# One opening stage in place of two: modulation setup, first normalization and decay gates

### What does this kernel compute?

```python
mod = (silu(c) @ wmod).reshape(2, 6, 1, 256)          # for each of two layers
sa, ca, ga, sb, cb, gb = (mod[:, i] for i in range(6))
ga = (2 * (ga >= 0) - 1) * maximum(abs(ga), 0.25)      # gb likewise
h = layernorm(x) * (1 + ca) + sa                       # x: (2, 1024, 256)
ba = h @ W_ba                                          # 64 columns: b and a of 32 heads
beta = sigmoid(b)
g = -exp(A_log) * softplus(a + dt_bias)
G = cumsum(g) in each chunk
# then: delta rule attention on h, feed-forward, second attention, second feed-forward
```

### Which lines change?

The two functions become one, `opening_phase`, without a block's end between them. The rows are loaded in four parts and stand ahead of most of the weights; only the first 512 columns of the first layer's modulation are loaded and computed before the tiles start, the other columns after the last tile. Tiles are taken in pairs, unrolled and skewed over the engines: normalization and modulation run on ScalarE, which writes `sh.h` directly (the DMA of each tile is gone), GpSimd makes the scale and the shift, and the gate rows are computed and finished between the pairs. In the series of the decay gates, a product and a sum become one instruction per term, and the two loops over 16 heads become one instruction each. The diff, cut to its core:

```diff
-def setup_phase(nc, A, sh, sem):
+SERIES = 10
+ATANH = [1.0 / ((2 * k + 1) * 4 ** k) for k in range(SERIES)]
+
+
+def opening_phase(nc, A, sh, sem):
...
-            for layer in range(2):
-                sp.dma_start(wmod[:, layer], A[f"L{layer}_wmod"].rearrange("(k p) n -> p k n", p=P)).then_inc(ld_wmod, 16)
-
+            w0, w1 = (A[f"L{layer}_wmod"].rearrange("(k p) n -> p k n", p=P) for layer in range(2))
             for b in range(B):
-                sp.dma_start(sh.x[:, :, b], A["L0_attn_hidden_states"][b].rearrange("(c p) d -> p c d", p=P)).then_inc(ld_rest, 16)
-            sp.dma_start(sh.masks[:], A["masks"]).then_inc(ld_rest, 16)
...
+                for half_x in range(2):
+                    cs = slice(half_x * CH // 2, (half_x + 1) * CH // 2)
+                    sp.dma_start(sh.x[:, cs, b], A["L0_attn_hidden_states"][b].rearrange("(c p) d -> p c d", p=P)[:, cs]).then_inc(ld_x[2 * b + half_x], 16)
+                if b == 0:
+                    sp.dma_start(sh.masks[:], A["masks"]).then_inc(ld_masks, 16)
+                    sp.dma_start(wmod[:, 0, :, 0:2 * DIM], w0[:, :, 0:2 * DIM]).then_inc(ld_mod, 16)
+            sp.dma_start(w_ba[:], A["L0_attn_W_ba"].rearrange("(k p) n -> p k n", p=P)).then_inc(ld_ba, 16)
+            sp.dma_start(wmod[:, 0, :, 2 * DIM:], w0[:, :, 2 * DIM:]).then_inc(ld_wmod[0], 16)
+            sp.dma_start(wmod[:, 1], w1).then_inc(ld_wmod[1], 16)
+            sp.dma_start(alog[:].rearrange("p a b -> p (a b)"), A["alog"].to_broadcast([P, 2 * HK])).then_inc(ld_late, 16)
+            sp.dma_start(dtb[:].rearrange("p a b -> p (a b)"), A["dtb"].to_broadcast([P, 2 * HK])).then_inc(ld_late, 16)
+            sp.dma_start(mid_mask[:], A["mid_mask"]).then_inc(ld_late, 16)
+            sp.dma_start(sh.block_masks[:], A["block_masks"]).then_inc(ld_late, 16)
+            sp.wait_ge(mid_sb, 1)
+            sp.dma_start(sh.sums.rearrange("s (m t) -> (s m) t", m=M).rearrange("(j p) t -> p j t", p=P),
+                         g_turned[:].rearrange("p (j t) -> p j t", t=P)).then_inc(mid_out, 16)
+            sp.wait_ge(mid_out, 16)
 
...
+            def statistics(p):
+                q = p % 2
+                dve.wait_ge(ld_x[p // 2], 16)
+                for t in range(2):
+                    if p >= 2:
+                        dve.wait_ge(mv, 2 * (p - 2) + t + 1)
+                    dve.bn_stats(stats[q][t][:], rows(p, t)).then_inc(st, 1)
+                for t in range(2):
+                    wait_apart(dve, sh, st, 2 * p + t + 1)
+                    if p >= 2:
+                        dve.wait_ge(sft, p - 1)
+                    dve.bn_aggr(mean_var[q][:, t, :], stats[q][t][:]).then_inc(mv, 1)
...
+            def near_mods():
+
+                dve.wait_ge(near_ps, 1)
+                dve.tensor_copy(sh.mod[:, 0, 0], mods[:, 0, 0]).then_inc(near, 1)
+                dve.tensor_scalar(sh.mod[:, 0, 1], mods[:, 0, 1], 1.0, None, ALU.add).then_inc(near, 1)
...
+            def rest_mods():
+                dve.wait_ge(rest_ps, 1)
+                dve.tensor_copy(sh.mod[:, 0, 2:6], mods[:, 0, 2:6]).then_inc(rest, 1)
+                dve.tensor_copy(sh.mod[:, 1], mods[:, 1]).then_inc(rest, 1)
+                dve.wait_ge(rest, 2)
+                for layer, s in ((0, 4), (1, 1), (1, 4)):
+                    dve.tensor_scalar(sh.mod[:, layer, s], sh.mod[:, layer, s], 1.0, None, ALU.add).then_inc(one, 1)
+                dve.wait_ge(one, 3)
...
+            def gate_part(n):
+
...
+                dve.wait_ge(gps, n + 1)
...
+                dve.tensor_scalar(sign[q][:], gate_ps[n][:], 0.0, 2.0, ALU.is_ge, ALU.mult).then_inc(sgn, 1)
+                dve.tensor_copy(mag[q][:], gate_ps[n][:]).then_inc(sgn, 1)
...
             dve.wait_ge(c_s, 3)
+            statistics(0)
...
+            statistics(1)
...
+            near_mods()
+            for p in range(2, LN_PAIRS):
+                statistics(p)
             for n in range(4):
...
+                gate_part(n)
+
+            dve.wait_ge(ba_sb, LN_PAIRS)
...
+            spread = lambda w: w[:].unsqueeze(2).to_broadcast([P, HK, CH * B, RATIO])
+            a_part = ba[:, :, :, :, 1, :].rearrange("p h c b r -> p h (c b) r")
+
+            link(dve.tensor_tensor(hbr(w1), a_part, spread(dtb), ALU.add))
+            link(dve.scalar_tensor_tensor(w2, w1, -1.0, w1, ALU.mult, ALU.min))
+            dve.wait_ge(gneg, 1)
             link(dve.tensor_scalar(w0, w0, 1.0, None, ALU.add))
             link(dve.reciprocal(w0, w0))
             link(dve.tensor_scalar(G[:, :, 0:4], w0.rearrange("p (s m) -> p s m", m=M), 0.5, None, ALU.mult))
...
-            for kh in range(HK):
-                ins = dve.tensor_tensor(hbr(w1)[:, kh], ba[:, kh, :, :, 1, :].rearrange("p c b r -> p (c b) r"),
-                                        dtb[:, kh:kh + 1, :].to_broadcast([P, CH * B, RATIO]), ALU.add)
-            link(ins)
-
-            link(dve.scalar_tensor_tensor(w2, w1, -1.0, w1, ALU.mult, ALU.min))
-            dve.wait_ge(neg, 2)
...
-            link(dve.tensor_scalar(w3, w2, 2.0, None, ALU.add))
+            dve.wait_ge(gneg, 2)
+
+            link(dve.tensor_scalar(alog[:], alog[:], -1.0, None, ALU.mult))
+            link(dve.tensor_scalar(w3, w2, 0.5, 1.0, ALU.mult, ALU.add))
             link(dve.reciprocal(w3, w3))
             link(dve.tensor_tensor(w3, w3, w2, ALU.mult))
             link(dve.tensor_tensor(w2, w3, w3, ALU.mult))
-            link(dve.tensor_scalar(w0, w2, 1.0 / 19, 1.0 / 17, ALU.mult, ALU.add))
-            for d in (15, 13, 11, 9, 7, 5, 3, 1):
-                link(dve.tensor_tensor(w0, w0, w2, ALU.mult))
-                link(dve.tensor_scalar(w0, w0, 1.0 / d, None, ALU.add))
-            link(dve.tensor_tensor(w0, w0, w3, ALU.mult))
-            link(dve.tensor_scalar(w1, w1, 0.0, None, ALU.max))
-            link(dve.scalar_tensor_tensor(w0, w0, 2.0, w1, ALU.mult, ALU.add))
-
-            for kh in range(HK):
-                ins = dve.scalar_tensor_tensor(hbr(g_flat[:])[:, kh], hbr(w0)[:, kh], -1.0,
-                                               alog[:, kh:kh + 1, :].to_broadcast([P, CH * B, RATIO]), ALU.mult, ALU.mult)
-            link(ins)
+            link(dve.tensor_scalar(w0, w2, ATANH[SERIES - 1], None, ALU.mult))
+            for c in range(SERIES - 2, 0, -1):
+                link(dve.scalar_tensor_tensor(w0, w0, ATANH[c], w2, ALU.add, ALU.mult))
+            link(dve.scalar_tensor_tensor(w0, w0, ATANH[0], w3, ALU.add, ALU.mult))
+            link(dve.scalar_tensor_tensor(w0, w1, 0.0, w0, ALU.max, ALU.add))
+            link(dve.tensor_tensor(hbr(g_flat[:]), hbr(w0), spread(alog), ALU.mult))
+            rest_mods()
             dve.wait_ge(cum, 1)
-            dve.tensor_copy(g_mid[:], cum_ps[0][:]).then_inc(mid, 1)
-            link(dve.tensor_copy(G[:, :, 4:8], cum_ps[0][:].rearrange("p (s m) -> p s m", m=M)))
+            dve.tensor_copy(g_mid[:], gate_ps[0][:]).then_inc(mid, 1)
...
+            pool.wait_ge(consts, 5)
+            for p in range(LN_PAIRS):
+                q = p % 2
+                pool.wait_ge(mv, 2 * p + 2)
+                if p >= 2:
+                    pool.wait_ge(nrm, p - 1)
+                pool.tensor_tensor(rstd[q][:], mean_var[q][:, :, 1], sh.pw[:, 1:2].to_broadcast([P, 2]), ALU.add).then_inc(var, 1)
+                pool.tensor_tensor(shift[q][:], mean_var[q][:, :, 0], minus[:], ALU.mult).then_inc(neg, 1)
+                pool.wait_ge(var, p + 1)
+                pool.tensor_tensor(rstd[q][:], rstd[q][:], sh.pw[:, 0:1].to_broadcast([P, 2]), ALU.pow).then_inc(pw, 1)
+                pool.wait_ge(pw, p + 1)
+                pool.wait_ge(neg, p + 1)
+                pool.tensor_tensor(shift[q][:], shift[q][:], rstd[q][:], ALU.mult).then_inc(sft, 1)
...
+            def turn(p):
+                pe.wait_ge(nrm, p + 1)
+                if p >= 2:
+                    pe.wait_ge(ht, p - 1)
+                for k in range(KT):
+                    for t in range(2):
+                        mm = pe.transpose(tr_ps[p % 2][:, k * 256 + t * P:k * 256 + (t + 1) * P], normed[p % 2][:, t, k * P:(k + 1) * P], ident)
+                mm.then_inc(trn, 1)
...
+                pe.wait_ge(ht, p + 1)
+                if p == 0:
+                    pe.wait_ge(ld_ba, 16)
+                if p >= 1:
+                    pe.wait_ge(ba_sb, p)
+                for t in range(2):
+                    at = (chunk(p, t) * B + batch(p)) * P
+                    for k in range(KT):
+                        mm = pe.matmul(ba_ps[:, t * 4 * HK:(t + 1) * 4 * HK], sh.h[:, k, at:at + P], w_ba[:, k, :],
+                                       start=(k == 0), stop=(k == KT - 1))
+                mm.then_inc(ba_mm, 1)
...
+            def gate_rows(n):
+                layer, part = n // 2, (2, 5)[n % 2]
+                pe.wait_ge(ld_wmod[layer], 16)
+                pe.wait_ge(c_r, 4)
                 for b in range(B):
...
                     for k in range(KT):
...
```

(252 more changed lines are left out.)

1 line of the change is left out of this document (removed).

### What did one profiled run look like?

How to read it: one execution, slowest core, us unless ns; L and a number is a source line. 1 busy time by engine, 2 the same in 40 slices (tenths; PEclk the granted TensorE clock), 3 DMA queues, 4 the chain that set the end, 5 groups by cost and what they waited for, 6 DMA issues and landing times. The chain is left out here.

```text
span 4095.4 us, 93652 instructions
## 1 busy us (share of the span) xinstructions
PE 3875.6 (95%) x29128; PEld 2172.7 (53%) x29128; DVE 3284.3 (80%) x7086; ACT 3035.6 (74%) x9804; POOL 1038.2 (25%) x1652
## 2 busy tenths in 40 slices
PE   5699999999999999999999999997879999999999
PEld 4366666666666666666666666665713333332555
DVE  4788888888888888888888888885588888885332
ACT  0488888888888888888888888886537777777221
POOL 1133333333333333333333333332303000000121
PEclk7799999999999999999999999998969999999899
DMA  2111111011111011110111101110120101010000
GB/s 81 35 33 31 37 31 31 27 31 37 31 31 37 26 37 28 29 37 26 37 31 31 37 28 31 30 31 23 34 75 16 16 19 20 16 16 1 6 6 11
DMA packets 148271, 119.92 MB, mean 29 GB/s; under 512 B 59169, under 2 KB 124705, under 8 KB 147778
## 3 DMA queue, kind: packets, MB, share of 16 engines
q1 hardware_dynamic: 148162, 118.54, 10.6%
HBM read 74.55 MB, written 6.29 MB: 20 GB/s over the span
## 5 line engine op out<-in xcount | busy, mean ns | idle before, releaser
L1932 ACT ACTIVATE probs<-s_ps 128x512 f32<-128x512 f32 x1024 | 555.0, 598 | 233.5 <-PE s_ps L1866 204.5
L2004 DVE TENSOR_REDUCE row_max<-m_ps 128x1 f32<-128x1024 f32 x512 | 609.2, 1217 | 83.7 <-PE m_ps L1855 83.7
L1239 POOL TENSOR_TENSOR gated<-o,z_silu 128x512 f32<-128x512 f32 x128 | 162.2, 1267 | 1605.4 <-DVE o L1109 1590.8
L1002 DVE SCALAR_TENSOR_TENSOR conv<-raw,taps,conv 128x512 f32<-128x512 f32 x768 | 550.3, 745 | 0.0
L540 PE MATMUL bank<-h_res,w_qkv 128*128 (+1 forms) x1024 | 510.2, 621 | 11.4 <-DMA w_qkv<-in_L_attn_W_qkvz 8.9
L1058 DVE COPY_PREDICATED z_neg<-block_masks_sb,bank 128x512 f32<-128x512 int32 x512 | 374.8, 732 | 145.2 <-PE bank L618 135.3
L879 ACT ACTIVATE r_blk<-bank 32x128 f32<-32x128 f32 x1536 | 405.5, 264 | 13.4
L1866 PE MATMUL s_ps<-q_rows,k_rows 99*128 99x512 bf16 x1024 | 310.0, 383 | 4.2 <-ACT probs L1932 3.5
L1855 PE MATMUL m_ps<-k_rows,q_rows 96*128 96x512 bf16 x1024 | 285.6, 395 | 30.0 <-DMA k_rows<-ones_row 21.5
L715 PE MATMUL bank<-w_out,o_t 128*128 (+1 forms) x1024 | 277.7, 394 | 0.8 <-ACT o_t L928 0.8
L592 PE MATMUL bank<-w_z,h_in 128*128 128x256 f32 x1024 | 278.1, 394 | 0.0
(11 more groups left out here) (289 smaller groups left out, 8512.4 us busy)
## 6 DMA issues: line engine op xcount, KB each, us to landing
h_in<-h_res SPq DMA_DIRECT2D x128, 256.0 KB, 2.6
decay<-gate_sums SPq DMA_DIRECT2D x128, 256.0 KB, 3.4
q_rows<-qk_rows SPq DMA_DIRECT2D x288, 32.0 KB
w_qkv<-in_L_attn_W_qkvz SPq DMA_DIRECT2D x16, 512.0 KB, 3.8
w_z<-in_L_attn_W_qkvz SPq DMA_DIRECT2D x16, 256.0 KB, 2.9
w_out<-in_L_attn_W_out SPq DMA_DIRECT2D x16, 256.0 KB, 3.3
wmod<-in_L_wmod SPq DMA_DIRECT2D x2, 1536.0 KB, 8.0
qk_rows<-qk_parts SPq DMA_DIRECT2D x16, 192.0 KB, 2.3
```

The source lines that it names most:

```text
L1002: dve.scalar_tensor_tensor(conv[j][:, a], src, w, conv[j][:, a], ALU.mult, ALU.add).then_inc(dve_conv, 1)
L1932: act.activation(probs[slot % 2][:, h, :], ring(u, p, ("s", slot, h))[:], ACT.Exp, scale=float(HD) ** -0.5).then_inc(exp, 1)
L2004: dve.tensor_reduce(row_max[hq][:, t % 16:t % 16 + 1], m_ps[t % 2][:], AX.X, ALU.max).then_inc(red, 1)
```

### How long did it take before?

| | before |
|---|---|
| median time | 4097.84 us (4093.12 to 4098.17, 3 runs) |
| profiled execution: time, span | 4097.16 us, 4095.4 us |
| TensorE, VectorE, ScalarE, GpSimd busy | 95%, 80%, 74%, 25% of the span |
| first matmul of `delta_phase` | 136.0 us after the span's start |
| mean granted TensorE clock | 0.971 |

### What did the forecast say?

The opening was taken as serial to the rest, its pairs bound by TensorE. Chain start near 48 us plus 35 put the delta stage near 83 us instead of 136, saving 53: 4045 us, range 4033 to 4061.

### Did it help?

Faster: a run takes 1.4% less time than it did.

| | before | after |
|---|---|---|
| median time | 4096.6 us (4 runs) | 4038.77 us (4033.85 to 4039.45, 4 runs) |
| ratio | | 0.9857 (95% interval 0.9842 to 0.9873) |
| profiled execution: time, span | 4097.16, 4095.4 us | 4038.77, 4037.0 us |
| gate chain starts on VectorE | 94.62 us | 41.29 us |
| first matmul of `delta_phase` | 136.01 us | 76.77 us |

The kernel became 57.8 us faster. The delta stage starts 59.2 us earlier, and what follows takes as long as it did (4095.4 - 136.0 against 4037.0 - 76.8), so the whole change lies in the opening.

What follows compares the result with a forecast made beforehand.

Steps and rivals of the forecast that it cites:

- What the opening saves comes off the end: Whole kernel: the change touches only the first 136.0 us, strictly serial to the rest; forecast saving 53 us.
- The pairs run from about 15 us: Opening: after first column weights (8 us), 16 of 96 records (3.4 us) and first statistics, powers and normalizations, pairs start.
- The loop is bound by TensorE: Pairs: 3.3 us each at the lower clock, 20 us for six steps, 4 for two last products, 8.9 for gate rows.
- at full clock in the pairs: Opening, side case: with TensorE at full clock during the pairs, it ends a few us earlier.
- From the chain's start to the delta stage: Gate chain: 41.4 us becomes 35; eight sums go (3.4 us), loops and waits save some 4, late copies add 1.3.
- The late modulation copies: Between the chain's start and the delta stage: they add about 1.3 us.
- If the clock falls before the late columns: Behind the last pair: at one half clock the late columns last some 30 us and stick out by about 10.
- the 80 records: Late modulation columns on TensorE behind the last pair: 17 us, under a chain of about 20.
- Strongest way to the other side: Delta stage: low TensorE clock over its first 120 us loses about 60 us against 53 won, 4106 us; slower 0.02.

### Why was the prediction right, and which term was mis-sized?

The main cause of the gain is that the opening stopped being a row of stages on one path: the gate chain starts at 41.29 us and not at 94.62, which is 53.3 of the 59.2 us by which the delta stage starts earlier. What single parts are worth was measured by undoing each alone. The dearest is the overlap: with all modulation columns and gate rows put back ahead of the first pair the kernel took 4063.8 us instead of 4038.8, 25.0 us more, of which some 5 were a wait for weights that the new order of the loads brings late. The skew between the pairs is the next: without it 4057.1 us (18.3 us more), because a pair then costs 5.54 us, the sum of its steps on ScalarE and TensorE, in place of 2.46. The order of the loads costs 6.6 us when it is put back (4045.4 us with the weights first), the longer series with its loops over heads 5.0 us (4043.8 us). That these prices add up to the gain is not shown, as no run undid two parts. What joining the two stages is worth by itself stays open too: in the kernel before TensorE stood still for 17.9 us between the last gate product and the first transposes, and no run puts that back alone.

Point by point:

- *What the opening saves comes off the end.* Right. The delta stage started 59.2 us earlier, and from its first matmul to the end it was 3959.4 us before and 3960.2 after.
- *The pairs run from about 15 us.* Late by 2.7 us: the first transposes of the loop (the third pair's) began at 17.66 us. On VectorE the statistics of the third pair stand behind the copy of the first modulation columns, which came at 13.9 us; statistics, power and normalization then had to pass before TensorE could go on.
- *The loop is bound by TensorE, 33 us (24 for transposes and W_ba products at 3.3 us a pair, 8.9 for gate rows).* This is the term that was mis-sized: the loop took 22.7 us (17.66 to 40.36). The gate rows took 8.9 of them from start to start, as forecast; transposes and W_ba products took 13.8 instead of 24. The larger reason, some 7.5 us, is the clock, its level read from the lengths of the records: behind the first block of gate rows the 8 records of a pair's W_ba products took 1.00 us instead of 1.81, so the last three pairs cost 1.3 us each and the two last products 2.5 together, which the sum had at 3.3 and 4. The prediction said that at full clock in the pairs the opening would end a few us earlier, but summed at the lower level throughout. The other reason, 2.5 us, is the cost of a pair at that level: the first three steps took 7.4 us, 2.5 each. The 3.3 us were busy times of the loop before, where TensorE worked in short bursts between waits at a granted clock of 0.50 (four transposes in two bursts 1.46 us, in the unbroken stream 1.06). There each group waited 0.2 to 0.8 us for another engine; in the stream a group starts before the one ahead has ended (21.02 against 20.16 + 1.06). So the chain started at 41.3 us and not at 48; this is the 6 us by which the kernel was faster than the 4045 us predicted. What stood last before the chain was VectorE and not TensorE: it finished the gate rows without a pause from 28.84 to 41.29 us, while the last copy of W_ba products was done at 40.68.
- *From the chain's start to the delta stage 35 us instead of 41.4.* The sum is right (35.5 us), in part by luck. The chain itself went from 26.6 to 19.7 us, 6.9 less where 7.4 were forecast. The late modulation copies, put at 1.3 us, cost nothing: they lay under the cumulative products, for which VectorE then still waited 1.59 us. In their place 1.0 us was lost to the clock: six of the records of these products were busy 4.40 us in place of 3.49, as the granted clock stayed at 0.50 until 66 us, while in the kernel before it rose during them (0.84 from 124 to 126 us). Merging the loops over heads is the same lesson as merging the terms: 16 instructions of 32 elements took 1.72 us, one of 512 elements 0.69. The Trainium skill, "VectorE: DVE Perf Modes", section on the TRN2 errata, says that VectorE's operations with a source in SBUF pay a fixed extra cost per instruction. The trace agrees: 185 ns for one of 32 elements, 692 for one of 512.
- *If the clock falls before the late columns, they last 30 us and stick out by 10.* The clock fell, but the cost did not come. The granted clock went from 1.00 to 0.50 between 42 and 46 us, and still the 80 records lasted 15.2 us (17 were forecast without a fall) and ended 5.6 us ahead of the chain's end. The rows of the kernel before from which their length was taken had been at the lower level already, as the last section shows.
- *Strongest way to the other side: a low clock over the first 120 us of the delta stage, 4106 us (its terms, 4098 - 53 + 60, give 4105).* Not seen. In both kernels the granted clock varies between 0.5 and 1.0 in the first 45 us of that stage and stands at 1.00 behind them, and the stage and all behind it take equally long.

### What carries over to other kernels?

When a stage ahead of a pipeline computes many things and the pipeline's first step needs one of them, load and compute that one and push the rest into the gaps of the pipeline and under the next serial chain: undoing that alone cost 25 us here, some 5 of them a wait for weights. Skew what goes back and forth between two engines. Take the cost of a step in an unbroken stream from a stretch that is unbroken: busy times out of short bursts overstated it by a third here (3.3 against 2.46 us a pair, both at the lower level of the clock). Then sum it at both levels of the clock: the same step cost 1.3 us at the higher one, which was the larger part of the miss. In a chain on one engine, count the instructions as well as their elements.
